# Turning the split row maxima through TensorE and the score ring, instead of by a VectorE transpose

**Profile.** One profiled execution on the slowest core, in us unless ns is written; L12 is line 12 of the kernel. 1 busy time (PEld: TensorE's weight loads), 2 busy tenths in 40 slices (PEclk: granted clock), 3 DMA queues, 4 the chain that ended last, 5 costly groups with the idle time before them and its releaser, 6 DMA issues.

```text
span 912.2 us, 12054 instructions
## 1 busy us (share of the span) xinstructions
PE 750.5 (82%) x3652; PEld 301.4 (33%) x3652; DVE 721.2 (79%) x1133; ACT 491.6 (54%) x598; POOL 420.0 (46%) x539
## 2 busy tenths in 40 slices
PE   6369999999999999988899954957776677677883
PEld 3112222222222222245678852412222222224421
DVE  4589999999999999746511116789999999998667
ACT  3227877777777777853333223865342343232664
POOL 3526633333333333103767771068968879671000
PEclk9669999999999999986999986959988989999997
DMA  5632222222222223112023313054533534430131
GB/s 132 201 118 56 53 56 58 58 53 57 53 58 58 54 55 99 43 48 70 24 70 110 99 64 99 16 185 151 167 131 117 179 122 157 150 106 0 47 93 46
DMA packets 56571, 80.10 MB, mean 88 GB/s; under 512 B 18804, under 2 KB 34600, under 8 KB 56520
## 3 DMA queue, kind: packets, MB, share of 16 engines
q1 hardware_dynamic: 43906, 64.60, 23.5%
q0 software_dynamic: 9728, 11.59, 4.7%
q10 hardware_dynamic: 2886, 3.25, 1.1%
HBM read 63.56 MB, written 12.45 MB: 83 GB/s over the span
## 4 chain that ended last, share of the span: by engine, by line
PE 54%; DVE 21%; issue 11%; POOL 5%; ACT 4%; DMA 2%; SPq 1%; DVEq 0%; ACTq 0%; POOLq 0%
PE pair L1565 13%; PE pair L1640 13%; PE pair L1559 9%; DVE arena L1412 7%; DVE arena L1406 6%; PE pair L1755 3%; POOL picked_d L706 3%; PE pair L1881 2%; PE pair L1767 2%; POOL arena L691 1%; DVE arena L1150 1%; ACT xres L308 1%; PE pair L1700 1%; PE pair L1587 1%; DVE ln_stats L278 1%
## 5 line engine op out<-in xcount | busy, mean ns | idle before, releaser
L1150 DVE TENSOR_REDUCE arena<-pair 128x1 f32<-128x512 f32 x512 | 327.1, 685 | 16.3 <-PE pair L1561 13.0
L818 ACT ACTIVATE arena<-pair 128x1024 f32<-128x1024 f32 x256 | 248.1, 1021 | 86.2 <-PE pair L1565 86.2
L759 POOL TENSOR_TENSOR arena<-arena 128x1024 f32<-128x1024 f32 x64 | 150.1, 2360 | 83.7 <-DVE arena L1406 44.5
L1406 DVE TENSOR_TENSOR_SCAN arena<-pair,arena 128x1024 f32<-128x1024 f32 x64 | 146.0, 2282 | 0.4 <-POOL arena L759 0.3
L995 ACT ACTIVATE pair<-arena,alog 128x1024 f32<-128x1024 f32 x64 | 71.4, 1117 | 134.3 <-DVE arena L1406 134.3
L1881 PE MATMUL pair<-arena,ident 128*128 128x512 f32 x256 | 131.0, 637 | 13.6 <-DVE arena L1418 11.7
L1640 PE MATMUL pair<-arena 128*32 128x512 f32 x1024 | 136.7, 606 | 0.6 <-ACT arena L818 0.6
L1565 PE MATMUL pair<-arena 99*128 99x512 bf16 x512 | 134.9, 386 | 1.4 <-DMA arena<-arena 1.2
L1559 PE MATMUL pair<-arena 64*128 64x512 bf16 x256 | 102.8, 402 | 21.5 <-DVE arena L1150 11.8
L1561 PE MATMUL pair<-arena 64*128 64x512 bf16 x256 | 102.9, 402 | 0.0
L585 POOL TENSOR_TENSOR arena<-arena 128x8 bf16<-128x8 f32 x32 | 6.3, 198 | 182.5 <-DVE arena L1153 182.5
(11 more groups left out here) (276 smaller groups left out, 939.8 us busy)
## 6 DMA issues: line engine op xcount, KB each, us to landing
arena<-b_rows_d SPq DMA_DIRECT2D x64, 512.0 KB, 4.2
arena<-in_L_ffn_w SPq DMA_DIRECT2D x16, 256.0 KB, 3.1
arena<-q_parts_d SPq DMA_DIRECT2D x32, 96.0 KB
arena<-q_parts_d POOLq DMA_DIRECT2D x32, 96.0 KB, 2.3
arena<-k_parts_d SPq DMA_DIRECT2D x32, 96.0 KB
arena<-xT SPq DMA_DIRECT2D x12, 256.0 KB
head_out_d<-arena SPq DMA_DIRECT2D x126, 18.0 KB
picked_d<-zero ACTq DMA_DIRECT2D x4, 512.0 KB
```

The costliest lines, as they stand in the source:

```text
L759: g.tensor_tensor(dBu[:, k % HRING, :], du[:, q, :], Bs[:, k % HRING, :], ALU.mult)\
L818: sc.activation(probs[:, kt % NPROB, :], st_pair[kt % 2][:, :], ACT.Exp, scale=SCALE)\
L1150: v.reduce_max(mx[:, mslot, n // 2, n % 2:n % 2 + 1], ring_bank[item % 3], AX).then_inc(s_("ring_read"), 1)
L1406: v.tensor_tensor_scan(hh[:, k % HRING, :], dA_pair[k % 2][:, :], dBu[:, k % HRING, :], 0.0, ALU.mult, ALU.add)\
```

**Old kernel.**

| what | value |
|---|---|
| median of 3 runs | 918.56 us (913.83 to 919.23) |
| the profiled execution | 913.83 us, its span 912.2 us |
| mean granted TensorE clock | 0.926 |
| busy: PE, DVE, ACT, POOL | 750.5, 721.2, 491.6, 420.0 us |

**Computes.**

```python
def _L0_attn_ref(x, ...):                       # x: (2, 1024, 128), 16 heads, head_dim 8
    q = split_heads(holo_linear(x, basis_q, phase_q, amp_q))
    k = split_heads(holo_linear(x, basis_k, phase_k, amp_k))
    v = split_heads(holo_linear(x, basis_v, phase_v, amp_v))
    attn = jnp.einsum('bhqd,bhkd->bhqk', q, k) * scale
    attn = jax.nn.softmax(attn, axis=-1)        # per head 1024 x 1024
    out = jnp.einsum('bhqk,bhkd->bhqd', attn, v)
    out = out.transpose(0, 2, 1, 3).reshape(Bsz, Ls, C)
    return holo_linear(out, basis_o, phase_o, amp_o)
```

**Patch.** The split maxima are turned by a matmul against the identity. Its result of 24 x 128 goes into a bank of the score ring as an item of its own, the fifth of each pass from unit 1 on (17 items in place of 16), and VectorE copies it from there to `mT` as bf16. One DMA in place of four places it in q. `split_max` and the last step of the reduce pass get waits that keep `mparts` from being overwritten too early.

```diff
-ITEMS, T_AT, SQ = 16, 4, 32
-MAX_LOADED = 4 * 16
+ITEMS, T_AT = 17, 4
+MAXT_READ = 16 + T_AT + 1
+LAST_READ = 16 + ITEMS + ITEMS * (UNITS - 2) + 1
...
-            def load_max(v, slot, m):
-
-                sp.wait_ge(s_("max_turned"), v + 1)
-                for k in range(P // SQ):
-                    dst = qbuf[96:99, slot, :].rearrange("r (t k i) -> r t k i", k=P // SQ, i=SQ)[:, :, k, :]
-                    sp.dma_start(dst, mT[SQ * k:SQ * k + 24, m, :]).then_inc(s_(f"max_loaded{slot}"), 16)
+            def load_max(count, slot, m):
+
+                sp.wait_ge(s_("ring_read"), count)
+                sp.dma_start(qbuf[96:99, slot, :], mT[0:24, m, :]).then_inc(s_(f"max_loaded{slot}"), 16)
...
                 if not (last and s > 1):
+                    pool.wait_ge(s_("ring_full"), MAXT_READ + ITEMS * u)
                     split_max(u + 2, s % 2, c or At(base + 4 * u))
...
-            def turn_max(v_unit):
-
-                dve.wait_ge(s_("max_split"), v_unit + 1)
-                v.transpose(mT[:, v_unit % 2, :], mparts[:, v_unit % 2, :]).then_inc(s_("max_turned"), 1)
-
-            def reduce_pass(v_unit, mslot, item):
-
-                for n in range(ITEMS):
-                    if n == T_AT and v_unit > 0:
-                        turn_max(v_unit - 1)
+            def reduce_pass(v_unit, mslot, item0, maxT_slot):
+
+                item = item0
+                for n in range(16):
+                    if n == T_AT and maxT_slot is not None:
+                        dve.wait_ge(s_("ring_full"), item + 1)
+                        v.tensor_copy(mT[0:24, maxT_slot, :], ring_bank[item % 3][0:24, 0:P]).then_inc(s_("ring_read"), 1)
+                        item += 1
                     dve.wait_ge(s_("ring_full"), item + 1)
                     v.reduce_max(mx[:, mslot, n // 2, n % 2:n % 2 + 1], ring_bank[item % 3], AX).then_inc(s_("ring_read"), 1)
                     item += 1
+                if v_unit >= 2:
+                    dve.wait_ge(s_("max_split"), v_unit - 1)
                 dve.wait_ge(s_("ring_read"), item)
...
+            def max_T(m, mslot, item):
+                pe.wait_ge(s_("max_split"), m + 1)
+                ring_wait(item)
+                t.matmul(ring_bank[item % 3][0:24, 0:P], mparts[:, mslot, :], ident_b[:], start=True, stop=True)\
+                    .then_inc(s_("ring_full"), 1)
...
             def unit(i, s, last):
                 u = 4 * i + s
-                item = ITEMS * (u + 2)
+                item = 33 + ITEMS * u
...
                 for j in range(KT):
+                    if 2 * j == T_AT and not (last and s == 3):
+                        if not scores:
+                            pe.wait_ge(s_("ring_read"), item)
+                        max_T(u + 1, (s + 1) % 2, item)
+                        item += 1
                     if scores and j % 2 == 0:
                         s_pair(v_slot, j, item)
                         item += 2
```

More of the change, by code:

```diff
@@ L152, in build @@
         mneg = ar(4 * 8).rearrange("p (s n) -> p s n", s=4)
-        mparts = ar(2 * SQ // 2).bitcast(BF16).rearrange("p (s n) -> p s n", s=2)
-        mT = ar(2 * SQ // 2).bitcast(BF16).rearrange("p (s n) -> p s n", s=2)
+        mparts = ar(2 * 12).bitcast(BF16).rearrange("p (s n) -> p s n", s=2)
+        mT = ar(2 * 64).bitcast(BF16).rearrange("p (s n) -> p s n", s=2)
         used[0] = 0
@@ L426, in _ @@
             for s in range(4):
-                sp.sem_inc(s_(f"max_loaded{s}"), MAX_LOADED)
+                sp.sem_inc(s_(f"max_loaded{s}"), 16)
             for s in range(2):
@@ L432, in _ @@
             store_parts(1)
-            load_max(0, 0, 0)
+            load_max(MAXT_READ, 0, 0)
             sp.wait_ge(s_("q_stored"), 6 * 16)
@@ L443, in unit @@
                 if not (last and s == 3):
-                    load_max(u + 1, (s + 1) % 4, (s + 1) % 2)
+                    load_max(LAST_READ if last and s == 2 else MAXT_READ + ITEMS * (u + 1), (s + 1) % 4, (s + 1) % 2)
                 else:
@@ L633, in _ @@
             ch(g.memset(carry[:, :].rearrange("p (w t) -> p w t", t=NT)[:, :, 0:1], 0.0))
-            ch(g.memset(mparts[:, :, 24:SQ], 0.0))
             for at, value in ((0, 1.0), (32, -1.0), (64, -1.0), (96, 1.0)):
@@ L1154, in reduce_pass @@
                     .then_inc(s_("max_ready"), 1)
-            reduce_pass(0, 0, 0)
-            reduce_pass(1, 1, ITEMS)
+            reduce_pass(0, 0, 0, None)
+            reduce_pass(1, 1, 16, 0)
             def normalise(b, dens, spread_banks):
@@ L1183, in unit @@
                 u = 4 * i + s
-                dve.wait_ge(s_(f"max_loaded{(s - 1) % 4}"), MAX_LOADED * (i + (1 if s else 0) + 1))
+                dve.wait_ge(s_(f"max_loaded{(s - 1) % 4}"), 16 * (i + (1 if s else 0)) + 16)
                 if not (last and s >= 2):
-                    reduce_pass(u + 2, s % 2, ITEMS * (u + 2))
+                    reduce_pass(u + 2, s % 2, 33 + ITEMS * u, (s + 1) % 2)
                 elif s == 2:
-                    turn_max(u + 1)
+                    dve.wait_ge(s_("ring_full"), 33 + ITEMS * u + 1)
+                    v.tensor_copy(mT[0:24, 1, :], ring_bank[0][0:24, 0:P]).then_inc(s_("ring_read"), 1)
                     normalise(0, "o_loaded0", bank[1:3])
@@ L1566, in st_half, with score_pass @@
                                 qbuf[0:99, slot, h * CH:(h + 1) * CH], start=True, stop=True)
-            def score_pass(slot, item):
+            def score_pass(v, slot, item, maxT_slot):
                 pe.wait_ge(s_(f"loaded{slot}"), UNIT_LOADED)
@@ L1572, in score_pass @@
                 for qt in range(KT):
+                    if 2 * qt == T_AT and maxT_slot is not None:
+                        max_T(v - 1, maxT_slot, item)
+                        item += 1
                     s_pair(slot, qt, item)
@@ L1576, in _ @@
             pe.wait_ge(s_("qk_cleared"), 1)
-            score_pass(0, 0)
-            score_pass(1, ITEMS)
-            pe.wait_ge(s_("max_loaded0"), MAX_LOADED * 2)
+            score_pass(0, 0, 0, None)
+            score_pass(1, 1, 16, 0)
+            pe.wait_ge(s_("max_loaded0"), 16 + 16)
             for kt in range(2):
@@ L1621, in unit @@
                         if j == KT - 2:
-                            pe.wait_ge(s_(f"max_loaded{u1_slot}"), MAX_LOADED * (i + (1 if s < 3 else 2) + 1))
+                            pe.wait_ge(s_(f"max_loaded{u1_slot}"), 16 * (i + (1 if s < 3 else 2)) + 16)
                         pe.wait_ge(s_("exp_done"), KT * u + j + 1)
```

**Effect.** Run time went up by 1.2%.

The changed kernel takes 929.24 us, the median of 5 runs (927.73 to 931.32), against 918.56 us before (913.83 to 919.57, 5 runs). The ratio is 1.0122, with a 95% interval of 1.0103 to 1.0142: slower by 10.7 us, and inside the predicted range. All 15 executions on record lie between 926.77 and 931.32 us. The profiled one took 928.43 us (span 926.8 us), 14.6 us more than the profiled one of before, which was the fastest of its five.

| interval from one row-maximum instruction of VectorE to the next | before | after |
|---|---|---|
| steady units | 10.44 us | 10.97 us |
| first to last of the 32 | 328.0 us | 343.4 us |
| interval 30 of 31 | 11.75 us | 10.97 us |

The account below looks back on a forecast made before the run. The prediction took VectorE's row-max reduces to bound the attention stage. New idle of 12 to 16 us, less about 1 us for lighter edges and transfers, gave +13 us: 931.5 us, 922 to 941 eight times in ten.

Parts of the forecast that it names:

- The mechanism and its size: Attention stage, behind the new ring item: VectorE's next reduce starts 0.5 to 0.6 us after the fourth, 0.4 to 0.5 us idle per unit.
- a fair exchange for the transpose: On VectorE, a PSUM copy of 24x128, estimated at 0.2 us, replaces the 0.20 us transpose and pays nothing.
- VectorE sets the pace: Attention stage: VectorE's row-max reduces set the time, 234.9 us busy in 240 us, a unit about 10.45 us.
- The 0.6 us for a refill: Score ring before the change: 0.6 us from a pair's release to a full bank, just hidden by a 0.65 us reduce.
- The ending on the other side: Score pair: first bank readable early, TensorE makes up the rest, copy hides nearly all refill; 917 us, within 1% given 0.18.
- 12 to 16 us for the ring: Attention stage: 0.4 to 0.5 us of new VectorE idle per unit over 31 passes, 12 to 16 us.
- lighter edges and transfers: Lighter edges of the attention stage and fewer maximum transfers give back about 1 us.
- off the path: The four small maximum transfers of a unit become one, said not to be on the path that sets the time.

**Why the prediction was right, and where a step was not.**

**The main cause, stated outright.** The turned maxima take one of the three banks of the score ring, so the pair of score matmuls behind them is released one reduce later, when the fourth of a unit ends, and VectorE has only a short copy left to do while TensorE fills the next bank (the refill). In the changed kernel TensorE stands idle 0.37 us once a unit and a unit takes 10.97 us in place of 10.44. The kernel before, with nothing but an empty item added to the ring, had a unit of 10.89 us and took 929.76 us; with the same matmul and no place in the ring it had a unit of 10.48 us and took 919.62 us.

**The mechanism and its size.** The prediction said that VectorE would start its next reduce 0.5 to 0.6 us after the fourth ends, in place of 0.1, for 0.4 to 0.5 us a unit. It measured 0.49 in place of 0.04 us, so 0.45 us for a unit. That the copy is a fair exchange for the transpose held too, though it takes 0.27 and not 0.2 us: the refill is longer than either.

**The step that failed: "VectorE sets the pace".** VectorE looked full, with 1.5 us of idle in 240 us. But TensorE's matmuls, whose ends are modelled, filled 240.00 of the same 240 us. With VectorE's reduces cut from 0.69 to 0.42 us each, the kernel before kept its unit of 10.44 us, though VectorE then idled for 94.4 of 240 us: TensorE alone needs that long, and VectorE was just fast enough to keep up. So an idle of VectorE is harmless where TensorE isn't held. It is a loss here because the late release holds TensorE as well, and neither engine has the slack to make up for it. The changed kernel's unit adds up on VectorE: 0.49 us from the fourth reduce to the fifth, 7.80 us for twelve reduces, 0.21 us around the row maximum and 2.48 us for four reduces are 10.98 us. When the first bank of the pair was released early instead, VectorE lost no time behind the copy. But the second matmul came no sooner, an idle of 0.38 us stood two reduces later, and the unit stayed at 10.97 us. With the change and with reduces of half the length no matmul waits for its release, and a unit takes 10.48 us, only 0.04 us more than without the change. The trace of before had a sign: the pair's weights loaded 0.2 us after the reduce that was said to release them, while in the changed kernel, where TensorE does wait, its pair starts 0.06 us after. The 0.6 us for a refill was 0.2 us of TensorE's other work and 0.4 us of refill.

**The ending on the other side** supposed that the first bank can be read early and that TensorE makes up for the rest. TensorE has no slack to do so, and the time went the forecast way.

**The terms of the sum.** The prediction had 12 to 16 us for the ring and 1 us back for lighter edges and transfers. Two terms were left out or too small. An added VectorE wait was not counted: it costs 0.08 us a unit (10.97 against 10.89 us without it), about 2.4 us over 30 units. And the four transfers, called off the path, are on it near the end of the stage: there they queue behind others, and TensorE waits for them. That cost 1.3 us in the profile of before and 1.0 to 3.9 us in the four profiles with four transfers, and nothing in the four with one. So the sum is 30 x 0.53 = 16 us less 1.0 to 3.9 us, an estimate of 12 to 15 us, against 10.7 measured (9.5 to 13.0 by the interval of the ratio). The two errors partly cancelled, so that the forecast of 13 us came so near is in part luck.

**What stays open.** Between the two profiled executions the sum holds: 16 us less 1.3 us is 14.7 us, against 14.6 us measured (928.43 less 913.83). But the profiled execution of before was its fastest, and its other runs, 4 to 6 us longer, have no profile. The kernel with the extra matmul alone lost 3.9 us to the four transfers in an execution of 921.05 us; that would account for part of it if those runs did the same, which is not shown. The start of the stage differs too: from 60 to 65 us the granted clock was between 0.50 and 1.00 in the eight profiles.

**What to carry to other kernels.**

In a ring of banks where the writer waits for two at a time, count a new item by the release that it moves, not by its own length: an empty item, a matmul of 0.22 us, took 0.45 us from every unit. A reader that is busy 99% of the time isn't thereby the limit. Look at the writer's busy time in the same stretch and at how long after its release it starts, or halve the reader's work, before taking the reader's idle for the loss. And a change that costs in the steady state can still shorten a queue at the edges, so put a term of its own on each transfer that disappears.

**What the runs showed of the hardware.**

- TensorE took 1.29 to 1.32 us for a pair of 64-row matmuls of 512 columns and either four bf16 matmuls of 512 columns or eight float32 ones of 512 columns with 32 weight columns each, at the full granted clock (1.0), with the reduces halved so that VectorE doesn't hold it. In the kernel before, the next work starts 0.32 us after a pair, 0.97 us after the first of the four and 0.99 us after the first of the eight.
- When TensorE is already waiting, it starts 0.06 us after the end of the reduce that releases it, and the reduce that waits for its bank starts 0.04 us after the modelled end of the matmul.
- A copy of 24x128 from a PSUM bank took 269 ns, a reduce of 128x512 there 685 ns and of 128x256 419 ns.
- SyncE took 0.70 to 0.87 us to issue each small transfer from one part of SBUF to another, 64 bytes of 24 rows or 256 bytes of them alike, so that here the number of transfers set the cost. The Trainium skill, "DMA: Bandwidth & Descriptors", Rules for kernel authors, advises to coalesce many small transfers into one; here that took the issue of a unit's maxima from 3.07 to 0.80 us.
